# Another order of small buffers in a fused adaLN, linear attention and mixture-of-experts kernel

## The diff under test

Three small buffers of 4 floats per partition (16 bytes, which take 32) are named at another place: `neg_half` from before `xa` to behind `val`, `rden` to between `state` and `middle`, and `token` to behind `middle`. Nothing else is different.

```diff
@@ -128,7 +128,6 @@
         expert_id = sb("expert_id", [P, E])
         slot_base = sb("slot_base", [P, E])
-        neg_half = sb("neg_half", [P, NT])
 
         xa = sb("xa", [P, NT, D])
@@ -145,8 +144,11 @@
         q1 = sb("q1", [P, GW])
         kt = sb("kt", [P, NT, P])
         val = sb("val", [P, NT, DV])
+        neg_half = sb("neg_half", [P, NT])
         state = sb("state", [P, DV])
+        rden = sb("rden", [P, NT])
         middle = sb("middle", [P, DV])
+        token = sb("token", [P, NT])
@@ -164,7 +166,6 @@
         rstd = [sb(f"rstd{n}", [P, NT]) for n in range(4)]
-        rden = sb("rden", [P, NT])
@@ -179,7 +180,6 @@
         next_slot = sb("next_slot", [P, E])
-        token = sb("token", [P, NT])
```

## The computation

```python
h = _layernorm(x, axis=-1) * (1 + ca) + sa
x = x + ga * attn_block(h)      # layer norm, Q/K/V, causal linear attention, output, layer norm, 256 -> 1024 -> 256 with gelu
h = _layernorm(x, axis=-1) * (1 + cb) + sb

# the experts, on h as [T, D]
gate_probs = jax.nn.softmax(xf @ gate_w.T, axis=-1)
topk_scores, topk_idx = jax.lax.top_k(gate_probs, 2)
topk_scores = topk_scores / jnp.sum(topk_scores, axis=-1, keepdims=True)
h = jax.nn.relu(jnp.einsum('td,ehd->teh', xf, w1) + b1)
expert_out = jnp.einsum('teh,edh->ted', h, w2) + b2
out = jnp.einsum('ted,te->td', expert_out, combine)
x = x + gb * out
```

## Baseline

| what | value |
|---|---|
| time, median of three (lowest to highest) | 808.12 us (806.08 to 812.22) |
| the profiled execution: its time, its span | 810.51 us, 808.9 us |
| TensorE busy, its weight loads busy | 752.9 us (93%), 689.5 us (85%) |
| VectorE, ScalarE, GpSimd busy | 587.1, 432.3, 330.6 us |
| chain that ended last, by engine | PE 53%, DVE 14%, issue 11%, POOL 10%, DMA 5% |
| the same chain from 170 to 330 us, by line, its first three | issue 17.5%, POOL slots L1818 14.2%, DMA slots<-h,pos_u 12.7% |
| TensorE busy from 250 to 350 us | 95.06 of 100 us |

### Profiler output for the unedited kernel

How to read it: one execution, slowest core, us unless ns; L and a number is a source line. 1 busy time by engine, 2 the same in 40 slices (tenths; PEclk the granted TensorE clock), 3 DMA queues, 4 the chain that set the end, 5 groups by cost and what they waited for, 6 DMA issues and landing times.

```text
span 808.9 us, 18413 instructions
## 1 busy us (share of the span) xinstructions
PE 752.9 (93%) x5568; PEld 689.5 (85%) x5569; DVE 587.1 (73%) x1697; ACT 432.3 (53%) x883; POOL 330.6 (41%) x318
## 2 busy tenths in 40 slices
PE   9858999989999999899899999999999999999982
PEld 6645978777887877699889998999998999999982
DVE  6569898888897978878577656766578656658673
ACT  3544556565647465644465645746564565464650
POOL 3140527272727362735533433542335233223443
PEclk9979999999999999999999999999999999999997
DMA  9600112130404050236534422452326232234442
GB/s 304 203 27 0 51 37 90 41 107 24 131 1 131 0 170 16 94 115 202 122 88 100 90 47 41 136 144 39 59 59 206 39 53 48 45 46 113 83 124 66
DMA packets 52209, 70.61 MB, mean 87 GB/s; under 512 B 6737, under 2 KB 44497, under 8 KB 52177
## 3 DMA queue, kind: packets, MB, share of 16 engines
q0 software_dynamic: 18336, 35.93, 19.2%
q1 hardware_dynamic: 33296, 33.77, 13.7%
q10 hardware_dynamic: 544, 0.52, 0.2%
HBM read 44.91 MB, written 26.34 MB: 88 GB/s over the span
## 4 chain that ended last, share of the span: by engine, by line
PE 53%; DVE 14%; issue 11%; POOL 10%; DMA 5%; DVEq 2%; ACT 2%; POOLq 0%; ACTq 0%
POOL slots L1818 5%; PE ff L460 5%; PE ff L462 4%; PE ff L461 4%; PE at L798 4%; PE at L796 4%; PE at L797 4%; PE at L460 3%; PE yp L796 3%; DMA slots<-h,pos_u 3%; PE at L461 3%; PE at L462 3%; PE yp L797 3%; PE yp L798 3%; POOL rstd L1786 2%
## 5 line engine op out<-in xcount | busy, mean ns | idle before, releaser
L1886 POOL DMA_INDIRECT out<-xn,tok_u x70 | 121.1, 1730 | 223.3 <-DVE xn L1582 204.7
L1561 DVE TENSOR_TENSOR act_lo<-r_ring,act_hi 128x256 fp32r<-128x256 f32 (+1 forms) x256 | 113.8, 463 | 82.4 <-ACT act_hi L1058 79.0
L460 PE MATMUL ff<-xt_hi,up_hi 128*128 128x256 f32 (+3 forms) x444 | 149.7, 337 | 10.4 <-DVE xt_lo L1550 3.0
L461 PE MATMUL ff<-xt_lo,up_hi 128*128 128x256 f32 (+3 forms) x444 | 144.1, 325 | 0.0
L462 PE MATMUL ff<-xt_hi,up_lo 128*128 128x256 f32 (+3 forms) x444 | 144.0, 324 | 0.0
L1057 ACT ACTIVATE r_ring<-ff,b_cur 128x256 f32<-128x256 f32 (+1 forms) x128 | 66.5, 519 | 130.4 <-PE ff L462 128.9
L460 PEld LDWEIGHTS ff<-xt_hi,up_hi 128*128 128x128 f32 x444 | 84.4, 190 | 26.2 <-issue 11.7
L462 PEld LDWEIGHTS ff<-xt_hi,up_lo 128*128 128x128 f32 x444 | 85.1, 192 | 6.1
L461 PEld LDWEIGHTS ff<-xt_lo,up_hi 128*128 128x128 f32 x444 | 85.0, 191 | 3.5
L796 PE MATMUL at<-down_hi,act_hi 128*128 128x256 f32 x304 | 84.2, 277 | 0.0
L798 PE MATMUL at<-down_hi,act_lo 128*128 128x256 f32 x304 | 84.2, 277 | 0.0
(11 more groups left out here) (315 smaller groups left out, 2137.0 us busy)
## 6 DMA issues: line engine op xcount, KB each, us to landing
hob<-slots SPq DMA_DIRECT2D x72, 132.0 KB
raw_down<-in_w POOLq DMA_DIRECT2D x9, 1024.0 KB, 6.7
raw_up<-in_w POOLq DMA_DIRECT2D x9, 1024.0 KB, 7.7
xa<-in_x SPq DMA_DIRECT2D x16, 256.0 KB, 4.5
out<-x SPq DMA_DIRECT2D x16, 256.0 KB, 2.5
xr<-in_x SPq DMA_DIRECT2D x12, 256.0 KB, 4.0
slots<-pad_rows SPq DMA_DIRECT2D x11, 264.0 KB, 4.9
out<-xn,tok_u POOLq DMA_INDIRECT x70, 3.9
```

The costliest lines, as they stand in the source:

```text
L460: pe.matmul(dst, lh, rh, start=(k == 0), stop=False)
L461: pe.matmul(dst, lh, rl, start=False, stop=False)
L1561: V.tensor_tensor(r_lo[:, m, 0:P * width], r_ring[:, m, 0:P * width], r_hi[:, m, 0:P * width].bitcast(F32), ALU.subtract).then_inc(s["r_sp ...
L1886: G_.indirect_dma_start(out.rearrange("b n d -> (b n) d"), bass.IndirectOffsetOnAxis(ap=tok_u[:, t:t + 1], axis=0), y[:, t, :], None, boun ...
```

## Measured

Slower: a run takes 1.0% more time than it did.

The kernel after took 819.26 us (816.26 to 821.52, four runs) against 810.17 us (806.08 to 813.16, four runs) for the kernel before beside it. The ratio is 1.0102, with a 95% interval of 1.0074 to 1.013. The change makes the kernel slower by 1%, 8.3 us by this ratio; the two medians lie 9.1 us apart. The instructions and their order on each engine are the same in both kernels; the profiled spans are 808.9 and 815.6 us.

The account below looks back on a forecast made before the run. TensorE was taken to bound the experts' stage, other engines the first stage's loop. Gains of 8.4 us (experts' up products) and 1.2 us (first stage) made -9.6 us: 808.1 to 798.5 us, range 791 to 809 us.

Parts of the forecast that it names:

- the down products were left as they were: Down-projections: the change leaves their operands as aligned as they were; no time was counted for them.
- the forecast's gain: Whole kernel: the terms sum to -9.6 us, from 808.1 to 798.5 us; the experts' up products give 8.4 us.
- the price of the 32 bytes: Experts' up products: the moving operand's 32-byte offset costs 6.4 ns each, worth 8.4 us over 1320 products.
- The strongest rival named in the forecast: Up products: 6.4 ns comes from weight tiles or six-product groups; time stays 808 us; within 1% had chance 0.41.
- the place of the effect: Experts' stage: TensorE is busy 87.46 of 90 us, so nearly all of 8.4 us lies on the end-setting path.
- the loop of the first stage: First stage's feed-forward: 384 products of 512 columns gain 4.9 us; other engines close the loop, so a quarter counts, 1.2 us.
- The forecast's reading of that stretch: First stage, 170 to 330 us: the chain of waits names GpSimd's scatter first, then its DMA, hardly TensorE.

## Review

### Why the prediction was wrong

**The main cause of the loss.** The experts' down products went from a start-to-start step of 113.4 ns to one of 118.7 ns on average. Before, 1341 of 1435 steps in the tiles from 400 to 780 us lay in phases of 113.4 to 113.8 ns (a phase is the down products, or the up products, of one tile) and the others in phases of 117.8; after, every phase lay at 118.5 ns or more. The reason is that `rden` and `token` pushed `act_hi` and `act_lo`, their stationary operand, 64 bytes further from the weights that stream past it: modulo 128 bytes the distance went from 64 to 0. With these two buffers alone moved, the kernel took 819.8 us against 810.5, the whole loss; a tile of the experts took 11.931 us instead of 11.646, and 7.3 us of the loss arose between 425 and 766 us, at 2.4 GHz throughout.

**Where the prediction failed first: that the down products were left as they were.** It said that the change leaves their operands as aligned as before, which is so by multiples of 64 bytes, and counted nothing for them. They are 3 x (304 + 256) = 1680 products in the experts; at 5.2 ns more each they lose up to 8.7 us there, the forecast's gain over again. That an operand starts on a multiple of 64 is not what sets the step: with every buffer shifted by 64 bytes, so that all distances are kept, the kernel took 810.6 us against 810.5, and a tile 11.647 us.

**Second: the price of the 32 bytes.** It read the difference between the up step of 120.0 ns and the down step of 113.6 ns as the cost of the up products' moving operand starting 32 bytes off. Once moved, the up step fell to 117.8 ns: 2.2 ns, not 6.4. For 1320 products that is 2.9 us, not 8.4. The remaining 4 ns are the difference between two steps that products show at one and the same distance between their operands, 113.3 and 117.8 ns. After the change the up products have the distance that the down products had before, 64 bytes modulo 128; about nine in ten of their steps lay in phases near 118 ns and the rest in phases of 113. The comparison of two kinds of product mixed two things. The strongest rival named in the forecast was that the 6.4 ns come from the weight tiles or from the short groups of six products, and not from the moving operand's start. That the start is not the reason held for two thirds of the 6.4 ns; that the weight tiles or the short groups are is not shown.

**Third: the gain that was there went into the down products.** With `neg_half` alone moved the up products are as fast as after the change, and act_hi lies where it was, but the time was 810.4 us against 810.5. 1153 of 1436 steps of the experts' down products (in the tiles from 400 to 780 us) lay in phases of 117.8 ns, where they had been at 113.4: 48 x 4.4 ns lost against 48 x 2.4 ns won in a tile, and the tile went from 11.646 to 82.23 / 7 = 11.747 us. That cost the profiled run 2.0 us between 425 and 766 us; it was still 1.3 us faster than that of the kernel before, in which TensorE was granted 1.2 GHz for 6.7 us more in all. What leaves a phase in one step or the other stays open. The distance between the operands of the transposes ahead of it is not enough to fix it: with that put back to what it was before, 969 of 1435 steps still lay in phases of 117.8 ns. Ten runs of that kernel fell into two groups, near 803 and near 810 us; only one run, of the slower group, was profiled, so whether the groups differ in these steps is not shown.

**Right: the place of the effect.** The experts' stage is set by TensorE, and a nanosecond a product shows there in full: 48 x (5.2 - 2.2) = 144 ns by the steps, 147 ns measured a tile. The forecast that the loop of the first stage would pass on little was right as well: its 512-column products got 3 ns faster each and its down products 4 ns slower, and from 100 to 320 us the kernel after fell back by only another 0.4 us. The forecast's reading of that stretch was a little off: in the chain that ended last, "issue" (time in which an engine waited for nothing that the profile shows) came first with 17.5%, ahead of the scatter with 14.2%.

**Open: the first 85 us.** In the profiled pair another 3.5 us of the loss arose there, where TensorE was granted 1.2 instead of 2.4 GHz for 27.3 us after and 17.1 us before. The kernel with everything shifted by 64 bytes, which took the time of before, had 20.5 us of it there, so this part varies without any change in the steps. The runs give an estimate of the clock's share. In 25 runs of the kernel before, the time falls by about 5.1 us for each 0.01 of mean granted clock (a straight line through them; they scatter about it by 1.1 us). The four runs of after had a mean clock of 0.971, those 25 one of 0.976, and they lie 6.1 us above that line; at 0.977 one took 816.3 us, and the five runs of before at that clock took 809.3 to 812.4. So some 6 us of the loss are there at the same clock, and some 2.5 us go with the lower one. By the mean steps over all experts' tiles, the down products lost 1680 x 4.65 ns = 7.8 us and the up products won 1320 x 2.55 ns = 3.4 us, which makes 4.4 of the 6 us; the rest is not accounted for. Whether the change lowers the clock is not shown: four runs are few, and with `rden` and `token` alone moved the mean clock was 0.975 and the four runs lay 9.5 us above the same line.

### What to carry to other kernels

Where TensorE sets the end and weights change with every product, compare the start-to-start steps of all groups of products before and after any change of the allocation order, also of those whose operands only shift: 64 bytes of small buffers ahead of the activations, moved alone, cost this kernel 1.2%. An operand's start on a round number is no guide; keep the distance between stationary and moving operands when buffers are moved, by padding or by naming small buffers behind the large ones. That is no guarantee: with `neg_half` alone moved the down products kept their distance, and most of them still went from 113.4 to 117.8 ns. A difference between two kinds of product is no measure of one property until that property alone has been changed.

### What the runs showed of the hardware

The step of 256-column products with a new 128x128 weight tile each, at 2.4 GHz, by the distance between the two operands modulo 128 bytes, as means over phases of one tile. The distance is the start of the moving operand minus that of the stationary one, counted from the order and the sizes of the buffers:

| distance | step, ns | seen in |
|---|---|---|
| 0 | 118.4 to 118.8, or 120.0 | down products, after, and with rden and token alone moved |
| 32 | 117 to 119 | values' products before |
| 64 | 113.3 to 114.3, or 117.8 | down products before, with neg_half alone moved, and with act_hi and act_lo 128 bytes further than before; up products after |
| 96 | 119.7 to 120.2 | up products before |

A phase keeps its step to its end where nothing interrupts it. Here is one at 117.8 ns in the trace of the kernel before, after a wait of 0.67 us for act_lo:

```profile
527.32 0.36 PE L796 MATMUL yp<-down_hi,act_hi 128*128 128x256 f32 x1 [0.67 <-DVE act_lo L1561]
527.51 0.28 PE L797 MATMUL yp<-down_lo,act_hi 128*128 128x256 f32 x1
...
530.46 0.28 PE L798 MATMUL at<-down_hi,act_lo 128*128 128x256 f32 x1
```

25 steps take 2.95 us, 0.118 us each, where the same 25 steps of the phase 35 us later take 2.84 us.

The loads of the next weight tile overlap the streaming of the current one (in the tile at 562 us before, a load of 0.19 us starts every 0.114 us, beside the products), so a collision of the two reads would explain why only their distance counts; no run here shows it directly. The Trainium skill, "TensorE: Matmul & The Clock Gate", section "Step-by-step: what each phase is for", says that TensorE reads the two operands through separate ports, and that loading the next weights takes no read bandwidth from the running product. The steps here differ by up to 6.6 ns in 113.4 with the distance between the two operands, with shapes and order the same; by the measurement the running product is not independent of where the weights beside it lie. Where the two meet is not shown.
